# Cross-attention with a routed feed-forward, one batch element per core: the head's order of Q and the scale, and K of group 0 in three pieces

## The chip, the cores and the metric

The kernel runs as one program on the 8 cores of a Trainium2 chip. Each core computes one of the eight batch elements and nothing is exchanged between cores. The metric is the device time in microseconds of the slowest core. A TensorE (PE), a VectorE (DVE), a ScalarE (ACT), a GpSimd (POOL) and a SyncE (SP) work on each core in parallel. Each runs its own instructions in order and waits on semaphores for the others.

## The reference, cut to what matters

```python
def attention(q, k, v, Wq, Wk, Wv, Wo):          # H = 16 heads of Dh = 8 channels
    qh = heads(q @ Wq.T); kh = heads(k @ Wk.T); vh = heads(v @ Wv.T)
    attn = einsum('bhnc,bhlc->bhnl', qh * Dm ** -0.5, kh)
    attn = softmax(attn, axis=2)                 # over the 256 queries n, not the keys
    attn = attn / sum(attn, axis=-1, keepdims=True)   # then over the 512 keys l
    return merge(einsum('bhnl,bhlc->bhnc', attn, vh)) @ Wo.T

x = x + attention(layernorm(x), ctx, ctx, Wq, Wk, Wv, Wo)      # x (8,256,128), ctx (8,512,128)
x = x + ffn(layernorm(x))    # E = 8 experts, H = 32: the top expert of each row, with gelu
```

The first layer norm divides each row of x by its standard deviation. The kernel takes that out of the product: it centres the rows of Wq, projects the raw x, and multiplies Q by `scale`, the factor of each query times the attention's constant.

## The kernel before

**Layout.** Keys lie on the partitions and queries on the free axis, 256 columns. A unit is one head with 128 keys, so there are 16 x 4 = 64 units. Two units share a PSUM bank, which makes 32 banks (`m` in the code), written in a ring of four. Heads go in four groups (`i`), each of four heads (`j`), so group 0 is banks 0 to 7, group 1 banks 8 to 15. A unit takes a scores product on PE (L732), a maximum over the queries on DVE (L514, two units at once, L508 and L512 for the first two), and an exp on ACT with its sum (L624). The sums' reciprocals weigh V (`v_hat`, POOL, L352), and PE sums exps times `v_hat` over keys (L740, "values").

**Precision.** Scores are computed from operands split in a rounded part and a rest. For group 0 the rows of K and Q are laid out four times in a head's 32 rows, and a column of -1 and 0 (`rest_of_k`, `rest_of_q`) turns half of the copies into rests. `k_rows` of group 0 is made by PE's product `project_k0` with `wk_rows` (L656), ACT's rounded copy `hi_k0` (L594) and DVE's `part_k0` (L418). Q of group 0 is PE's product (L681), DVE's multiplication by the scale (`q`, L425), the rounded copy (L427) and the rest (L429). Groups 1 to 3 use `k_all`, the whole K product (L660), whose parts POOL makes (L340 to L345) and SP's DMAs move into `k_rows`.

**The head.** SP loads x, then the key pack in two parts (`KEY_PARTS`: Wk, eleven constant columns and half of the context; the other half), then Wv, and, after a wait for the keys, the feed-forward's weights. ACT's queue loads Wq. `wk_rows` is made from Wk by an ACT copy (L597). PE does 28 warm-up matmuls on constants (L651), transposes x (L666), centres Wq (L670), does three fillers (`keep_busy`), K's first half (L656), the spread of the scale over the partitions (L676, into bank Y), Q (L681, into bank Z), K's second half, and the two halves of the whole K (L660). ACT copies the spread to `scale` (L606), and DVE's `q` reads `scale` and bank Z. POOL makes the scale's power (L312).

**The order behind it.** It is written out by hand. PE, DVE and ACT each run through the banks, and a table `jobs` says after which bank `m` an engine does something else. `project_q1` (L691) is at bank 2 on PE and `make_q1` (L436) at bank 2 on DVE: Q of group 1. POOL turns it into `q_rows` of group 1 (L360 to L365), spreads that over four `q_block` tiles, one for each head (L317), with the parts of the whole Q in between (L327, L331), and then weighs V for the first time (L352). Scores of bank 8 wait for the first of these blocks, bank 9 for the second, 10 for the third and 11 for the fourth (L717). The first values stand behind bank 11 on PE (`VALUES`) and wait for the first `v_hat` (L746). Scores of bank m wait for the exps of bank m - 4 (L718).

Of the kernel before, what the change touches and what calls it, by code (L numbers as in the profile page):

```python
# [4 lines left out]
F32 = mybir.dt.float32  # L5
F32R = mybir.dt.float32r
BF16 = mybir.dt.bfloat16
ALU = mybir.AluOpType
# [4 lines left out]
P = 128  # L13
D = 128
# [30 lines left out]
WARMUPS = 28  # L45
BUSY = {"keys": 3, "normalise": 3, "copy_o_t": 5, "rstd": 8}

PROJECT_Q1 = 2
# [14 lines left out]
KEY_COLS = P + CONSTS + L  # L63
KEY_PARTS = (slice(0, P + CONSTS + L // 2), slice(P + CONSTS + L // 2, KEY_COLS))
# [9 lines left out]
def cross_attention_moe(nc, x, query_in, key_in, value_in, ffn_in, b2_in, out):  # L74

    with ExitStack() as stack:  # L76
# [6 lines left out]
        def sem(name):  # L83
# [10 lines left out]
        wk_t, ctx_t = key_pack[:, 0:P], key_pack[:, P + CONSTS:KEY_COLS]  # L94
# [33 lines left out]
        wk_rows = sb("wk_rows", [P, P])  # L128
# [5 lines left out]
        k_rows = sb("k_rows", [P, GROUPS, L], F32R)  # L134
        q0 = sb("q0", [P, N])
# [53 lines left out]
            "x_loaded queries_loaded keys_loaded rest_of_keys_loaded values_loaded ffn_loaded b2_loaded y0_stored y1_stored "  # L189
            "zero_filled filled ident_ready centre_ready consts_ready v_hat_zeroed ones_filled "  # L190
            "stats_done moments_done scaled_var_ready q_scale_ready x_turned x_t_ready wk_rows_ready wq_centred wq_rows_ready wq_c_ready "
            "scale_spread scale_ready k0_projected k0_hi_ready k0_ready q0_projected q0_made q0_hi_ready q0_ready "
# [22 lines left out]
        def scores_of(u):  # L215

            if u == 1:
                return O[:, 0:N]
            return S[u // PAIR % RING][:, u % PAIR * N:(u % PAIR + 1) * N]

# [178 lines left out]
        def _(dve):  # L399
# [16 lines left out]
            def part_k0(n):  # L416
                dve.wait_ge(s["k0_hi_ready"], n + 1)
                dve.scalar_tensor_tensor(k_rows[:, 0, KEY_HALVES[n]], k0_hi[:, KEY_HALVES[n]].bitcast(F32), rest_of_k,  # L418
                                         (S[2], G)[n][:, 0:L // 2], ALU.mult, ALU.add).then_inc(s["k0_ready"], 1)
# [14 lines left out]
            def make_q1():  # L434
                dve.wait_ge(s["q1_projected"], 1)
                dve.tensor_tensor(q1[:, :], scale[:, :], G[:, 0:N], ALU.mult).then_inc(s["q1_made"], 1)  # L436
# [62 lines left out]
            after(COPY_MERGED, copy_merged)  # L499
            after(PROJECT_Q1, make_q1)  # L500
# [86 lines left out]
        def _(act):  # L587
# [4 lines left out]
            def hi_k0(n):  # L592
                act.wait_ge(s["k0_projected"], n + 1)
                act.activation(k0_hi[:, KEY_HALVES[n]], (S[2], G)[n][:, 0:L // 2], ACT.Copy).then_inc(s["k0_hi_ready"], 1)  # L594
# [12 lines left out]
            hi_k0(1)  # L607
            act.activation(wq_c[:, :], S[1][:, 0:P], ACT.Copy).then_inc(s["wq_c_ready"], 1)
# [3 lines left out]
            act.activation(k_all[:, KEY_HALVES[1]], Z[:, 0:L // 2], ACT.Copy).then_inc(s["k_made"], 1)  # L612
            act.wait_ge(s["first_max_ready"], 1)
            for m in range(BANKS):
# [32 lines left out]
        def _(pe):  # L647
# [7 lines left out]
            def project_k0(n):  # L655
                pe.matmul((S[2], G)[n][:, 0:L // 2], wk_rows[:, :], ctx_t[:, KEY_HALVES[n]], start=True,  # L656
                          stop=True).then_inc(s["k0_projected"], 1)
# [4 lines left out]

            pe.wait_ge(s["x_loaded"], 16)
# [4 lines left out]
            pe.wait_ge(s["queries_loaded"], 16)  # L668
            pe.wait_ge(s["centre_ready"], 1)
            pe.matmul(S[1][:, 0:P], centre[:, :], wq_t[:, :], start=True, stop=True).then_inc(s["wq_centred"], 1)  # L670
            keep_busy(S[3], BUSY["keys"])
            pe.wait_ge(s["wk_rows_ready"], 1)
            project_k0(0)
# [5 lines left out]
            pe.wait_ge(s["x_t_ready"], 1)  # L679
            pe.wait_ge(s["wq_rows_ready"], 1)  # L680
            pe.matmul(Z[:, 0:N], wq_rows[:, 0, :], x_t[:, :], start=True, stop=True).then_inc(s["q0_projected"], 1)  # L681
# [24 lines left out]
            def scores(m):  # L706
                i, half = m // GROUP_BANKS, m // TILES % HALVES
                if i == 0:
                    pe.wait_ge(s["k0_ready"], half + 1)
# [13 lines left out]
                for b in range(PAIR):  # L723
                    i, j, l = of_unit(m * PAIR + b)
# [201 lines left out]
```

## Time and profile before

| What | us |
| --- | --- |
| Median of 3 runs (lowest, highest) | 49.96 (49.93, 50.12) |
| The profiled execution's own time | 49.99 |
| Its span, slowest core (core 0) | 48.2 |
| Spans of the eight cores | 47.7 to 48.2 |
| Granted clock of TensorE, by core | 0.985 to 1.000 |

The span reaches from a core's first instruction to its last. The profiled execution's time is 1.8 above it, which is what lies around the span. A line of the profile has the engine, the line of the code, the tiles written and read (`out<-in`), the shapes and the count. PEld is PE's weight load. `SPq` or `POOLq` is an engine's own instruction queue. A bracket behind a line is the idle time of the engine before it, and who ended it. Lines of the timeline merge instructions of one kind that touch, and then the duration is from the first's start to the last's end.

### The profile page before, as it was taken

The numbers are of one execution on the slowest core, as the hardware profiler recorded it, in microseconds if no ns is written. First come the engines' busy times: TensorE is split into PE (matmuls) and PEld (weight loads), VectorE is DVE, ScalarE is ACT, GpSimd is POOL, SyncE is SP. The second block draws the span as 40 slices with busy tenths as digits, with TensorE's granted clock in tenths as the row PEclk, the third lists the DMA queues.
The fourth block names the chain that finished last, engine by engine and source line by source line (L and its number), as shares of the span: only waits on it lengthen the run. The fifth ranks groups of instructions, "written<-read, shape, count | busy, mean of one in ns | idle before, by whom it ended". The sixth has DMA issues, their size and how long they took to land.

```text
span 48.1 us, 1142 instructions; the slowest of 8 cores (47.7 to 48.2 us)
## 1 busy us (share of the span) xinstructions
PE 42.1 (87%) x346; PEld 28.8 (60%) x346; DVE 34.1 (71%) x98; ACT 36.3 (76%) x150; POOL 19.2 (40%) x48
## 2 busy tenths in 40 slices
PE   3999999789689699999999999699899999977900
PEld 3999895667478544388375454446533388765700
DVE  1033249899999996974997999978957852959420
ACT  0925266499999999999999999999999903609300
POOL 3875800799899892089028620300200000320000
PEclk9999999999999999999999999999999999999996
DMA  0393155002444322342210000000000000000021
GB/s 0 84 283 78 51 149 196 0 0 55 109 107 104 92 49 59 73 95 69 61 27 0 7 14 0 0 0 0 0 0 0 0 0 0 14 0 0 0 62 47
DMA packets 2134, 2.27 MB, mean 47 GB/s; under 512 B 456, under 2 KB 1616, under 8 KB 2128
## 3 DMA queue, kind: packets, MB, share of 16 engines
q1 hardware_dynamic: 1840, 2.06, 17.5%
q10 hardware_dynamic: 288, 0.13, 1.0%
q8 instruction: 3, 0.05, 0.4%
q14 instruction: 3, 0.02, 0.2%
HBM read 1.01 MB, written 0.13 MB: 24 GB/s over the span
## 4 chain that ended last, share of the span: by engine, by line
ACT 44%; PE 22%; issue 18%; DVE 8%; POOLq 2%; POOL 1%; DVEq 0%
ACT expd L624 43%; PE scores L651 7%; PE o_acc L740 2%; PE scores L656 2%; PE scores L732 2%; POOLq L76 2%; DVE neg_max L514 1%; PE mixed_too L676 1%; PE mixed_too L872 1%; DVE q_rows L429 1%; PE mixed L850 1%; PE mixed_too L867 1%; PE general L872 1%; DVE neg_max L508 1%; DVE q L425 1%
## 5 line engine op out<-in xcount | busy, mean ns | idle before, releaser
L624 ACT ACTIVATE expd<-scores,neg_max 128x256 f32<-128x256 f32 x63 | 27.0, 688 | 0.6 <-DVE neg_max L508 0.6
L624 ACT ACTIVATION_READ_ACCUMULATOR expd<-scores,neg_max 128x1 f32 x63 | 21.7, 394 | 0.0
L514 DVE TENSOR_REDUCE neg_max<-scores 128x2 f32<-128x512 f32 x31 | 20.1, 677 | 1.9 <-PE scores L732 1.7
L732 PE MATMUL scores<-q_block,k_rows 128*128 128x256 f32 x56 | 13.2, 325 | 1.6 <-ACT expd L624 1.1
L732 PEld LDWEIGHTS scores<-q_block,k_rows 128*128 128x128 f32 x56 | 8.4, 188 | 7.7 <-issue 7.3
L740 PE MATMUL o_acc<-expd,v_hat 128*32 128x256 f32 x128 | 10.1, 390 | 0.2 <-POOL v_hat L352 0.2
L317 POOL TENSOR_SCALAR q_block<-q_rows,key_pack 128x256 fp32r<-128x256 f32 x12 | 5.6, 478 | 3.1 <-DMA q_rows<-q_parts 3.0
L651 PE MATMUL scores<-const-bfloat16-1.0 128*128 128x128 bf16 x44 | 4.8, 285 | 0.8 <-PEq L919 0.8
L352 POOL TENSOR_TENSOR v_hat<-v_ones,recip_sum 128x72 f32<-128x72 f32 x7 | 2.2, 311 | 7.8 <-DVE recip_sum L456 7.8
L651 PEld LDWEIGHTS scores<-const-bfloat16-1.0 128*128 128x128 bf16 x44 | 4.3, 134 | 0.9 <-issue 0.7
L740 PEld LDWEIGHTS o_acc<-expd,v_hat 128*32 128x32 f32 x128 | 2.9, 108 | 3.1 <-DVE v_hat L484 0.9
L396 POOL TENSOR_TENSOR rstd<-var,minus_half 128x2 f32<-128x2 f32 x1 | 0.7, 705 | 7.4 <-DVE var L548 7.4
L639 ACT ACTIVATE hid<-hid_in,hid_bias 128x128 f32<-128x128 f32 x4 | 1.4, 393 | 1.2 <-DVE hid_in L567 1.2
L590 ACT ACT_TABLE_LOAD x1 | 1.3, 1283 | 1.2 <-PEq L919 1.2
L337 POOL TENSOR_SCALAR q_block<-q_rows,key_pack 128x256 fp32r<-128x256 f32 x2 | 0.9, 479 | 2.9 <-DVE q_rows L429 2.9
L405 DVE BATCH_NORM_STATS2 stats<-x_sb 128x6 f32<-128x128 f32 x2 | 0.5, 284 | 2.1 <-DMA x_sb<-x 2.1
L633 ACT ACTIVATE hid_raw<-scores 128x256 f32<-128x256 f32 x2 | 0.8, 383 | 1.1 <-PE scores L844 1.1
L732 PE MATMUL scores<-q_rows,k_rows 32*128 32x256 f32 x7 | 1.4, 321 | 0.2 <-DVE q_rows L429 0.2
L418 DVE SCALAR_TENSOR_TENSOR k_rows<-k_hi,key_pack,scores 128x256 fp32r<-128x256 f32 x1 | 0.5, 480 | 1.5 <-ACT k_hi L594 1.5
L732 PEld LDWEIGHTS scores<-q_rows,k_rows 32*128 32x128 f32 x7 | 1.0, 182 | 0.7 <-issue 0.6
L702 PE MATMUL o_acc<-wv_t,key_pack 128*128 128x128 f32 x8 | 1.3, 283 | 0.1
L345 POOL TENSOR_TENSOR k_parts<-k_all,k_parts 128x256 fp32r<-128x256 f32 x2 | 1.4, 730 | 0.0
(156 smaller groups left out, 65.8 us busy)
## 6 DMA issues: line engine op xcount, KB each, us to landing
k_rows<-k_parts SPq DMA_DIRECT2D x12, 64.0 KB, 2.0
ffn_pack<-ffn_in SPq DMA_DIRECT2D x1, 401.0 KB, 2.9
q_rows<-q_parts SPq DMA_DIRECT2D x8, 32.0 KB, 2.0
key_pack<-key_in SPq DMA_DIRECT2D x1, 197.5 KB, 2.5
x_sb<-x SPq DMA_DIRECT2D x1, 128.0 KB, 2.4
key_pack<-key_in SPq DMA_DIRECT2D x1, 128.0 KB, 3.9
wq_t<-query_in ACTq DMA_DIRECT2D x1, 64.0 KB, 2.6
wv_t<-value_in SPq DMA_DIRECT2D x1, 64.0 KB, 3.6
```

The source lines that it names most:

```text
L76: with ExitStack() as stack:
L317: pool.tensor_scalar(q_block[:, i - 1, j, :], q_rows[:, i - 1, :].bitcast(F32), of_head[:, j:j + 1], 1.0, ALU.mult, ALU.mult).then_inc(s[f ...
L345: pool.tensor_tensor(k_parts[:, 1, KEY_HALVES[n]], k_all[:, KEY_HALVES[n]], k_parts[:, 0, KEY_HALVES[n]].bitcast(F32), ALU.subtract).then_ ...
L352: pool.tensor_tensor(v_hat[:, half_units(i, half), slot(i)].rearrange("p (j b) c -> p j b c", b=PAIR), v_ones[:, half * PAIR:(half + 1) * ...
L514: dve.tensor_reduce(neg_max[:, m * PAIR:(m + 1) * PAIR], S[m % RING][:, :].rearrange("p (b n) -> p b n", b=PAIR), AX.X, ALU.max, negate=Tr ...
L590: act.activation(warm[:, :], zero[:, :], ACT.Exp)
L624: act.activation(expd[:, u, :], scores_of(u), ACT.Exp, bias=neg_max[:, u:u + 1], scale=1.0, accum_out=sum_of(u)).then_inc(s["exps_done"], 1)
L639: act.activation(hid[:, a, cols], hid_in[:, a, cols], ACT.Gelu, bias=hid_bias[:, a:a + 1], scale=1.0).then_inc(s["gelu_done"], 1)
L651: pe.matmul(bank[:, 0:P], busy, busy, start=True, stop=True)
L702: ins = pe.matmul(O[:, l * P:(l + 1) * P], ctx_t[:, l * P:(l + 1) * P], wv_t[:, :], start=True, stop=True)
L732: ins = pe.matmul(scores_of(m * PAIR + b), k, q, start=True, stop=True)
L740: return pe.matmul(O[j * ROWS:(j + 1) * ROWS, 0:N], v_hat[:, u, :], expd[:, u, :], start=(l == 0 and i in (0, PACKED)), stop=(l == LB - 1 ...
```

## The change

1. The host lays out `wk_rows` and puts it in front of the key pack in the place of Wk, and Wk itself goes to the end. ACT's copy goes away. The key pack comes in three parts: `wk_rows`, the constants and 128 keys (267 columns); the next 128 keys; the other 256 keys with Wk.
2. K of group 0 is made in three pieces of 128, 128 and 256 keys. The first is made in the head, the second behind it. The third is projected on PE behind bank 1, copied by ACT behind the exps of bank 0, and made by DVE behind the maximum of bank 2.
3. On PE the centring of Wq comes before the transposes of x. K's first piece and two fillers follow, then Q, then the spread of the scale.
4. ACT copies raw Q from its bank (`q0_raw`). DVE multiplies it by the spread, which it reads in its bank. `scale` is copied after that.
5. Q of group 1 moves from bank 2 to bank 3 on PE, behind V's first half, and on DVE. It waits for all three pieces of K, as it writes the bank that the third piece is read from. Scores of bank 4 wait for the third piece too. Warm-ups go from 28 to 26.

```diff
-WARMUPS = 28
-BUSY = {"keys": 3, "normalise": 3, "copy_o_t": 5, "rstd": 8}
-PROJECT_Q1 = 2
+WARMUPS = 26
+BUSY = {"keys": 2, "normalise": 3, "copy_o_t": 5, "rstd": 8}
+PROJECT_K0 = 1
+PROJECT_Q1 = 3
-KEY_COLS = P + CONSTS + L
-KEY_PARTS = (slice(0, P + CONSTS + L // 2), slice(P + CONSTS + L // 2, KEY_COLS))
+CTX = P + CONSTS
+KEY_COLS = CTX + L + P
+KEY_PARTS = (slice(0, CTX + P), slice(CTX + P, CTX + L // 2), slice(CTX + L // 2, KEY_COLS))
+K0_PIECES = (slice(0, P), slice(P, L // 2), slice(L // 2, L))
...
+        def k0_bank(n):
+
+            return (S[2][:, 0:P], S[2][:, P:L // 2], G[:, 0:L // 2])[n]
...  SP
-            sp.dma_start(key_pack[:, KEY_PARTS[1]], key_in[:, KEY_PARTS[1]]).then_inc(s["rest_of_keys_loaded"], 16)
+            sp.dma_start(key_pack[:, KEY_PARTS[1]], key_in[:, KEY_PARTS[1]]).then_inc(s["more_keys_loaded"], 16)
+            sp.dma_start(key_pack[:, KEY_PARTS[2]], key_in[:, KEY_PARTS[2]]).then_inc(s["rest_of_keys_loaded"], 16)
...  DVE
-            dve.wait_ge(s["q0_projected"], 1)
-            dve.wait_ge(s["scale_ready"], 1)
-            dve.tensor_tensor(q0[:, :], scale[:, :], Z[:, 0:N], ALU.mult).then_inc(s["q0_made"], 1)
+            dve.wait_ge(s["q0_raw_ready"], 1)
+            dve.wait_ge(s["scale_spread"], 1)
+            dve.tensor_tensor(q0[:, :], q0_raw[:, :], Y[:, 0:N], ALU.mult).then_inc(s["q0_made"], 1)
...
+            after(PROJECT_K0 + 1, part_k0, len(K0_PIECES) - 1)
             after(PROJECT_Q1, make_q1)
...  ACT
-            act.wait_ge(s["keys_loaded"], 16)
-            act.activation(wk_rows[:, :].rearrange("p (j x c) -> p j x c", j=TILES, c=C), by_head(wk_t, 0),
-                           ACT.Copy).then_inc(s["wk_rows_ready"], 1)
             act.wait_ge(s["x_turned"], 1)
             act.activation(x_t[:, :], S[0][:, 0:N], ACT.Copy).then_inc(s["x_t_ready"], 1)
+            hi_k0(0)
...
-            hi_k0(0)
-            act.wait_ge(s["scale_spread"], 1)
+            act.wait_ge(s["q0_projected"], 1)
+            act.activation(q0_raw[:, :], Z[:, 0:N], ACT.Copy).then_inc(s["q0_raw_ready"], 1)
+            act.activation(wq_c[:, :], S[1][:, 0:P], ACT.Copy).then_inc(s["wq_c_ready"], 1)
+            hi_k0(1)
+            act.wait_ge(s["q0_made"], 1)
             act.activation(scale[:, :], Y[:, 0:N], ACT.Copy).then_inc(s["scale_ready"], 1)
-            hi_k0(1)
...
+                if m == PROJECT_K0 - 1:
+                    hi_k0(len(K0_PIECES) - 1)
...  PE
+            pe.wait_ge(s["keys_loaded"], 16)
+            project_k0(0)
             keep_busy(S[3], BUSY["keys"])
-            pe.wait_ge(s["wk_rows_ready"], 1)
-            project_k0(0)
+            pe.wait_ge(s["x_t_ready"], 1)
+            pe.wait_ge(s["wq_rows_ready"], 1)
+            pe.matmul(Z[:, 0:N], wq_rows[:, 0, :], x_t[:, :], start=True, stop=True).then_inc(s["q0_projected"], 1)
             pe.wait_ge(s["q_scale_ready"], 1)
...
+            pe.wait_ge(s["more_keys_loaded"], 16)
+            pe.wait_ge(s["k0_ready"], 1)
+            project_k0(1)
             pe.wait_ge(s["rest_of_keys_loaded"], 16)
-            project_k0(1)
             project_k(0)
-            pe.wait_ge(s["q0_made"], 1)
+            pe.wait_ge(s["q0_raw_ready"], 1)
             project_k(1)
 
             def project_q1():
                 pe.wait_ge(s["wq_rows_ready"], 2)
-                pe.wait_ge(s["k0_ready"], 2)
+                pe.wait_ge(s["k0_ready"], len(K0_PIECES))
...  scores(m)
-                    pe.wait_ge(s["k0_ready"], half + 1)
+                    pe.wait_ge(s["k0_ready"], half * PAIR + 1)
...
+                    if m * PAIR + b == 1:
+                        pe.wait_ge(s["k0_ready"], 2)
...
-            after(PROJECT_Q1, project_q1)
+            after(PROJECT_K0, project_k0, len(K0_PIECES) - 1)
             for half in range(HALVES):
                 after(PROJECT_V[half], project_v, half)
+            after(PROJECT_Q1, project_q1)
```

## Rows read from the trace of the kernel before

**Rows 1.** The page, part 1: busy time, share of the span, instructions.
```profile
PE 42.1 (87%) x346; PEld 28.8 (60%) x346; DVE 34.1 (71%) x98; ACT 36.3 (76%) x150; POOL 19.2 (40%) x48
```
**Rows 2.** The chain of waits, core 0: start, duration, what.
```profile
1.18 3.68 DMA key_pack<-key_in
...
4.88 0.32 ACT wk_rows L597
...
8.58 0.14 issue
...
9.57 8.57 ACT expd L624 x39
```
**Rows 3.** The chain of waits, core 1.
```profile
0.76 3.14 PE scores L651 x28
3.91 0.43 PE scores L666 x2
...
5.08 0.96 PE scores L656 x2
6.04 0.64 PE mixed_too L676 x4
...
7.19 0.43 DVE q L425
...
9.45 2.68 ACT expd L624 x11
```
**Rows 4.** The view of the cores: span and granted clock.
```profile
core 0: 48.2 us, clock 0.988
...
core 6: 47.7 us, clock 1.000
```
**Rows 5.** The chain of waits, core 6.
```profile
9.02 3.10 ACT expd L624 x13
```
**Rows 6.** Windows, core 0: stretch, its length, engines' busy time (instructions), PEclk, DMA share, GB/s.
```profile
16.70:22.55 5.85, 5.83 (x54) 3.61 (x54) 4.35 (x9) 5.85 (x31) 3.63 (x9) 1.00 0.32 76
```
**Rows 7.** The timeline of PE, core 0: start, duration, engine, line, operation.
```profile
12.00 0.70 PE L696 MATMUL general<-x_t,wq_c 128*128 128x256 f32 x2
...
16.72 0.47 PE L732 MATMUL scores<-q_block,k_rows 128*128 128x256 f32 x2 [0.39 <-ACT expd L624]
17.12 0.64 PE L740 MATMUL o_acc<-expd,v_hat 128*32 128x256 f32 x8
```
**Rows 8.** The timeline of DVE, core 0.
```profile
8.49 0.47 DVE L418 SCALAR_TENSOR_TENSOR k_rows<-k_hi,key_pack,general 128x256 fp32r<-128x256 f32 x1
...
9.78 1.28 DVE L514 TENSOR_REDUCE neg_max<-scores 128x2 f32<-128x512 f32 x2
10.98 0.41 DVE L436 TENSOR_TENSOR q<-scale,general 128x256 f32<-128x256 f32 x1
...
22.59 1.29 DVE L514 TENSOR_REDUCE neg_max<-scores 128x2 f32<-128x512 f32 x2 [0.65 <-PE scores L732]
```
**Rows 9.** The timeline of POOL, core 0.
```profile
11.71 0.40 POOL L360 CAST q_hi<-q 128x256 fp32r<-128x256 f32 x1
...
15.99 0.48 POOL L317 TENSOR_SCALAR q_block<-q_rows,key_pack 128x256 fp32r<-128x256 f32 x1
16.43 0.32 POOL L352 TENSOR_TENSOR v_hat<-v_ones,recip_sum 128x72 f32<-128x72 f32 x1
```
**Rows 10.** The timeline of ACT, core 0.
```profile
7.68 0.38 ACT L594 ACTIVATE k_hi<-general 128x256 fp32r<-128x256 f32 x1 [0.48 <-PE general L656]
```
**Rows 11.** The DMA view, core 1: issue, KB, us from issue to landing.
```profile
key_pack<-key_in SPq DMA_DIRECT2D x1, 197.5 KB, 2.6
```
**Rows 12.** Windows of the head, core 0; last two columns: DMA share, GB/s.
```profile
1.50:3.50 2.00, 2.00 (x22) 2.00 (x21) 0.15 (x1) 1.15 (x2) 1.64 (x5) 1.00 1.04 204
3.50:4.25 0.75, 0.75 (x7) 0.75 (x6) 0.72 (x5) 0.00 (x0) 0.00 (x0) 1.00 0.12 22
4.25:5.00 0.75, 0.75 (x6) 0.50 (x5) 0.21 (x2) 0.12 (x1) 0.59 (x1) 1.00 0.69 225
```

More of the change, by code:

```diff
@@ L93, in cross_attention_moe @@
         b2_sb = sb("b2_sb", [E, D])
-        wk_t, ctx_t = key_pack[:, 0:P], key_pack[:, P + CONSTS:KEY_COLS]
+        wk_rows, ctx_t, wk_t = key_pack[:, 0:P], key_pack[:, CTX:CTX + L], key_pack[:, CTX + L:KEY_COLS]
         rest_of_k, rest_of_q, rest_of_q1 = (key_pack[:, P + n:P + n + 1] for n in range(3))
@@ L127, in cross_attention_moe @@
         x_t = sb("x_t", [P, N])
-        wk_rows = sb("wk_rows", [P, P])
         wq_c = sb("wq_c", [P, P])
@@ L134, in cross_attention_moe @@
         k_rows = sb("k_rows", [P, GROUPS, L], F32R)
+        q0_raw = sb("q0_raw", [P, N])
         q0 = sb("q0", [P, N])
@@ L417, in part_k0 @@
                 dve.wait_ge(s["k0_hi_ready"], n + 1)
-                dve.scalar_tensor_tensor(k_rows[:, 0, KEY_HALVES[n]], k0_hi[:, KEY_HALVES[n]].bitcast(F32), rest_of_k,
-                                         (S[2], G)[n][:, 0:L // 2], ALU.mult, ALU.add).then_inc(s["k0_ready"], 1)
+                dve.scalar_tensor_tensor(k_rows[:, 0, K0_PIECES[n]], k0_hi[:, K0_PIECES[n]].bitcast(F32), rest_of_k,
+                                         k0_bank(n), ALU.mult, ALU.add).then_inc(s["k0_ready"], 1)
             dve.wait_ge(s["keys_loaded"], 16)
             part_k0(0)
-            dve.wait_ge(s["q0_projected"], 1)
-            dve.wait_ge(s["scale_ready"], 1)
-            dve.tensor_tensor(q0[:, :], scale[:, :], Z[:, 0:N], ALU.mult).then_inc(s["q0_made"], 1)
+            dve.wait_ge(s["q0_raw_ready"], 1)
+            dve.wait_ge(s["scale_spread"], 1)
+            dve.tensor_tensor(q0[:, :], q0_raw[:, :], Y[:, 0:N], ALU.mult).then_inc(s["q0_made"], 1)
             dve.wait_ge(s["q0_made"], 1)
@@ L435, in make_q1 @@
                 dve.wait_ge(s["q1_projected"], 1)
+                dve.wait_ge(s["scale_ready"], 1)
                 dve.tensor_tensor(q1[:, :], scale[:, :], G[:, 0:N], ALU.mult).then_inc(s["q1_made"], 1)
@@ L593, in hi_k0 @@
                 act.wait_ge(s["k0_projected"], n + 1)
-                act.activation(k0_hi[:, KEY_HALVES[n]], (S[2], G)[n][:, 0:L // 2], ACT.Copy).then_inc(s["k0_hi_ready"], 1)
-            act.wait_ge(s["keys_loaded"], 16)
-            act.activation(wk_rows[:, :].rearrange("p (j x c) -> p j x c", j=TILES, c=C), by_head(wk_t, 0),
-                           ACT.Copy).then_inc(s["wk_rows_ready"], 1)
+                act.activation(k0_hi[:, K0_PIECES[n]], k0_bank(n), ACT.Copy).then_inc(s["k0_hi_ready"], 1)
             act.wait_ge(s["x_turned"], 1)
             act.activation(x_t[:, :], S[0][:, 0:N], ACT.Copy).then_inc(s["x_t_ready"], 1)
+            hi_k0(0)
             act.wait_ge(s["wq_rows_ready"], 1)
@@ L612, in _ @@
             act.activation(k_all[:, KEY_HALVES[1]], Z[:, 0:L // 2], ACT.Copy).then_inc(s["k_made"], 1)
+            act.wait_ge(s["scale_ready"], 1)
             act.wait_ge(s["first_max_ready"], 1)
@@ L655, in project_k0 @@
             def project_k0(n):
-                pe.matmul((S[2], G)[n][:, 0:L // 2], wk_rows[:, :], ctx_t[:, KEY_HALVES[n]], start=True,
-                          stop=True).then_inc(s["k0_projected"], 1)
+                pe.matmul(k0_bank(n), wk_rows, ctx_t[:, K0_PIECES[n]], start=True, stop=True).then_inc(s["k0_projected"], 1)
             def project_k(n):
@@ L661, in project_k @@
                           stop=True).then_inc(s["k_projected"], 1)
+            pe.wait_ge(s["queries_loaded"], 16)
+            pe.wait_ge(s["centre_ready"], 1)
+            pe.matmul(S[1][:, 0:P], centre[:, :], wq_t[:, :], start=True, stop=True).then_inc(s["wq_centred"], 1)
             pe.wait_ge(s["x_loaded"], 16)
@@ L678, in _ @@
             ins.then_inc(s["scale_spread"], 1)
-            pe.wait_ge(s["x_t_ready"], 1)
-            pe.wait_ge(s["wq_rows_ready"], 1)
-            pe.matmul(Z[:, 0:N], wq_rows[:, 0, :], x_t[:, :], start=True, stop=True).then_inc(s["q0_projected"], 1)
+            pe.wait_ge(s["more_keys_loaded"], 16)
+            pe.wait_ge(s["k0_ready"], 1)
+            project_k0(1)
             pe.wait_ge(s["rest_of_keys_loaded"], 16)
-            project_k0(1)
             project_k(0)
-            pe.wait_ge(s["q0_made"], 1)
+            pe.wait_ge(s["q0_raw_ready"], 1)
             project_k(1)
@@ L884, in by_group @@
         return w.T.reshape(D, TILES, GROUPS, C).transpose(0, 2, 1, 3).reshape(D, P)
+    wk = by_group(f("L0_xattn_Wk"))
+    wk_rows = np.broadcast_to(wk[:, 0:ROWS].reshape(D, TILES, 1, C), (D, TILES, PARTS * PARTS, C)).reshape(D, P)
     rests = np.zeros((P, 3), np.float32)
@@ L907, in layout @@
             "query_in": by_group(f("L0_xattn_Wq")),
-            "key_in": np.concatenate([by_group(f("L0_xattn_Wk")), rests, of_head0.reshape(P, TILES), of_head.reshape(P, TILES),
-                                      ctx[b].T], axis=1),
+            "key_in": np.concatenate([wk_rows, rests, of_head0.reshape(P, TILES), of_head.reshape(P, TILES),
+                                      ctx[b].T, wk], axis=1),
             "value_in": f("L0_xattn_Wv").T, "ffn_in": ffn, "b2_in": f("L0_ffn_b2")})
```

10 lines of the change are left out of this document (3 added, 7 removed).

## The prediction

> All times are us. "First exp" is the start of the first `expd` of L624; +x is x us after it, measured on the profiled core 0.
>
> **What bounds the kernel now.** I read the page's head first: PE, DVE and ACT are all busy for 71 to 87% of the span [rows 1], so no share names the limit and the order of the work has to be read. The chain of waits of core 0 comes next [rows 2]: the key load lands at 4.86, ACT copies it into `wk_rows`, PE projects, DVE makes `q`, and at 9.57 the exps start. On core 1 the chain has no DMA [rows 3]: it is TensorE's own queue, warm-ups, transposes, centring, fillers, K, the scale's spread, and `q` at 7.19. So the head has two limits that end close together, the first key part and TensorE's queue.
>
> The view of the cores gives the rest. Core 0 starts its exps at 9.57 and spans 48.2, core 6 at 9.02 and 47.7 [rows 2, 4, 5]. The difference is 38.6 and 38.7. So everything behind the first exp is one rigid block of 38.6, and the slowest core is the one with the last first exp. The change can do two things: move the first exp, and lengthen the block.
>
> Inside the block ACT looks like the bound, but one stretch isn't its own. From 16.70 to 22.55 PE is busy 5.83 of 5.85 [rows 6]. It enters after `scores` bank 11, whose start at 16.72 waited for an exp, and goes straight on with the first values at 17.12 [rows 7]. At its end DVE, which makes the maximum that each exp needs, has idled 0.65 for PE's scores of bank 16, at 22.59 [rows 8]. So whatever delays PE's entry at 16.72 or 17.12 delays the exp of bank 16, and with it the end, by the same amount. What stands right before that entry is POOL: the last `q_block` of group 1 from 15.99 and the first `v_hat` from 16.43 to 16.75 [rows 9].
>
> **The head, part by part.** I take core 1, because there the key part isn't late. The 28 warm-ups take 3.14, 0.112 each [rows 3]. The printed granted clock is 1.00 for all of it, but a 128-column warm-up in 0.112 is 1.1 columns per ns, which is the 1.2 GHz level. Two fewer end 0.22 earlier, at 3.68.
> - The centring goes in front of the transposes; each takes 0.43 [rows 3]. Centring ends at 4.11, the transposes at 4.54. The scale's statistics are ready before both.
> - `wk_rows` comes from the host: the ACT copy (0.32) and its two hand-overs go [rows 2]. K's first piece is 128 columns of the 256 that take 0.96 at this clock [rows 3]: 0.43, ending at 4.97. Two fillers at the warm-ups' 0.112: 5.19.
> - Q's product stands next. It needs `x_t`, a 256-column copy on ACT, 0.38 like `k_hi` [rows 10], from 4.58: ready at 4.96, hidden. It has the shape of the K product, 0.96: ends 6.15.
> - The spread follows on PE, 0.64 [rows 3]: ends 6.79. Meanwhile ACT copies raw Q, 0.38 again: 6.17 to 6.55, hidden under the spread. Before, the copy of the spread into `scale` filled most of the time between the spread's end (6.68) and `q` (7.19); it leaves the path and comes behind `q`, where ACT has time until the first exp.
> - DVE's `q` starts at 6.82 instead of 7.19, and also no longer waits for the 256-column K pass: a 128-column piece is done by then. From `q` to the first exp it is 9.45 - 7.19 = 2.26 [rows 3], unchanged. First exp at 9.08; I take 9.1 for the slowest core, 0.5 before core 0's 9.57.
>
> Bounds of the 9.1: if the tensor clock is at its upper level before Q's product (one of the same form, weights and all, takes 0.70 at 12.00 [rows 7]), Q ends at 5.9, the spread by 6.4, and the first exp is at 8.7; if it stays low through the spread, 0.2 more, 9.3. The key part is the other term. On core 0 it was there at 4.86 [rows 2], on core 1 2.6 after its issue, before 3.9 [rows 11]. Core 0's DMA moved 204 GB/s from 1.50 to 3.50, 408 thousand bytes, then 22 GB/s up to 4.25, then 225 [rows 12]: there is a pause, and x, Wq and the key part (128, 64 and 197.5 KB, 399 thousand bytes) end just where it begins, so stragglers fall behind it. The new part has 267 columns, 133.5 KB, and the three come to 333 thousand bytes, some 0.3 of loading before the pause. So I take the part as landed by 4.5 on every core, which is all that PE's order asks. The fourth key DMA on SP costs one more issue ahead of `wv_t`, and 64 KB more (Wk now comes twice) stand ahead of the last part; by 5.00 the three windows had moved 594 thousand bytes, which is x, Wq, all keys and Wv (581.5 KB, 595 thousand), so at 225 GB/s the last part comes by about 5.3, and its first reader is a product at about 7.0. If it landed only after 7.0, the two `k_all` copies ahead of the exps on ACT would start to push them; by twice 0.38 before 9.1 they have about 0.6 of air.
>
> **The block: what the third piece of K costs.** Two things.
> (a) ACT's `hi_k0(2)` now stands between the exps of bank 0 and bank 1. It costs at most its 0.38 [rows 10], and a copy that follows on a busy ACT overlaps a little: I take 0.3.
> (b) Bank 4 and Q's part 1 both wait for the third piece, and that is made late. On DVE the maxima of banks 1 and 2 start at 9.78 and the next operation at 10.98 [rows 8]: so the third piece starts at +1.41 and takes 0.47 as the 256-column `k_rows` does: ready at +1.88. Its inputs are in time: PE can project it after bank 1, ACT ends its copy at +1.2. PE waits 0.14 for DVE [rows 2], then project_q1 takes 0.70 like the product of the same form at 12.00 [rows 7]: +2.72. `make_q1` on DVE, 0.41 [rows 8]: +3.17. Before, it was made at 10.98 + 0.41, +1.82. On POOL the first operation on it, at 11.71 = +2.14, was held by POOL's own queue (0.32 after q1 was made); it now starts when q1 is there plus the same 0.14 of hand-over: +3.31, so 1.17 later.
> POOL's chain from there to the last `q_block` is its own work, in one order: 11.71 to 16.47. So that `q_block` is ready at 6.90 + 1.17 = +8.07 and `v_hat` at +8.35 [rows 9]. With a hand-over of 0.05 to 0.14 PE's bank 11 then starts at +8.12 to +8.21 instead of +7.15 (16.72), and the first values 0.40 behind it as now. The full PE stretch starts 0.97 to 1.06 later, I take 1.0, and nothing in it is cover, since before the change too DVE was idle for PE at its end. (a) is swallowed by this. The block grows from 38.6 to 39.6. Behind the waiting project_q1 PE also holds the scores of bank 4, and DVE behind `make_q1` their maximum; what ACT loses there comes before the PE stretch and is inside the 1.0 too.
> Bounds of the 1.0: at least 0.3, if the stretch absorbs the late POOL chain; at most 1.3, if q1's whole delay of 1.35 arrives.
>
> **Sum.** 9.1 + 38.6 + 1.0 = 48.7 of span; the profiled execution lay 49.99 - 48.2 = 1.8 above its span: 50.5. It stands at the median of the runs, 49.96, within 0.03. The forecast is 0.5 slower, 1.1%.
>
> **Rivals.**
> A. The late q1 is absorbed: the third piece costs only ACT's 0.3 and the head's gain stays. For it: ACT is busy 5.85 of 5.85 through the PE stretch [rows 6], as a sole bound would be. Against it: the DVE idle for PE at 22.59. Time: 9.1 + 38.6 + 0.3 + 1.8 = 49.8 at most, 49.7 with the overlap: faster. It decides where the POOL chain has over 0.9 of slack to PE.
> B. The head gains more, because the slowest core's clock rises or its keys come earlier than I take: first exp at 8.7, with the block 1.0 longer: 48.3 + 1.8 = 50.1, no change.
> C. The first key part still lands at 4.86 on some core with a low clock: K's piece ends at 5.31, the fillers at 5.52, Q at 6.48, the spread at 7.0, first exp at 9.3: 9.3 + 39.6 + 1.8 = 50.7. For it: the pause may come at a time and not at a count of bytes. The Trainium skill's "DMA: Bandwidth & Descriptors", section "Anatomy of one DMA — SWDGE (gpsimd) path", fits a DMA as 2.0 fixed plus its bytes over 436 GB/s, which makes the part an estimated 0.15 earlier and no more, on this side; core 0 and core 1, 4.86 and before 3.9 for the same bytes, don't agree with one fixed cost.
> D. The change does not do what it says: DVE's `q` waits for the spread or the raw copy as long as before. First exp 9.5, block 39.6: 50.9.
>
> **How the numbers follow.** Forecast 0.55 (50.5); A 0.16; B 0.15; C 0.08; D 0.06. About 0.5% (0.25) is what a measurement can tell from no change. A is faster but for a few hundredths of chance at its edge: faster 0.15. B is same, with a little of A and of the forecast's lower edge: same 0.17. The rest is slower, 0.68. The range leaves out half of A and half of D: 49.7 to 50.9; the forecast's own range, with the first exp from 8.9 to 9.3, is 50.3 to 50.7.
>
> **What would show it.** In the changed kernel: `q` on DVE at 6.8 on the slowest core with the key part landed before 4.5 (head right); `make_q1` ending 3.2 after the first exp and POOL's first operation on it 0.14 later (third piece right); PE starting bank 11 after POOL and not after ACT, at +8.1, and the end 39.6 after the first exp. If the end is 38.9 after it, the step that carries POOL's delay into the PE stretch was wrong and the kernel is faster. If `q` starts after 7.2, the head is wrong.

## The result, and the profile after

All times are us, and "first exp", +x and "block" are used as in the prediction.

| What | before | after |
| --- | --- | --- |
| Median (lowest, highest) | 49.98 (49.93, 50.12) | 50.76 (50.62, 51.15) |
| Profiled execution, its span | 49.99, 48.2 | 50.8, 49.0 |
| First exp, mean of the cores; latest | 9.31; 9.57 | 8.97; 9.37 |
| Block: first exp to the end | 38.55 to 38.71 | 39.58 to 39.71 |

The time after over the time before is 1.0154, with a 95% interval of 1.0114 to 1.0193: slower by 1.5%, 0.8. The forecast was 50.5. The head gained 0.2 on the latest core, the block lost 1.0 on every core. Some executions of most of these kernels take 1.5% more than the fastest or longer; a median counts them, and a ratio leaves them out.

The chain of waits of the changed kernel, core 6, the slowest (start, duration, what):

```profile
0.76 2.93 PE scores L663 x26
3.69 0.53 PE scores L676 x2
4.22 0.43 PE scores L680 x2
4.65 0.43 PE scores L668 x2
5.08 0.21 PE scores L663 x2
5.29 1.05 PE mixed L687 x2
6.34 0.61 PE mixed_too L690 x4
6.98 0.02 DVEq L432
7.05 0.43 DVE q L433
...
11.33 0.68 PE general L704 x2
12.04 0.43 DVE q L445
12.53 0.41 POOL q_hi L368
...
16.83 0.47 POOL q_block L325
17.30 0.24 issue
17.54 0.47 PE scores L747 x2
18.01 0.57 PE o_acc L755 x8
...
23.39 0.70 DVE neg_max L524
24.12 2.30 ACT expd L634 x11
```

Before, core 0's chain ran on ACT from 9.57 without a break for 39 exps [rows 2]. Now it leaves ACT behind the first scores and goes through the third piece of K, `q1` (L445), six steps of POOL and the entry of the first values on PE, and comes back to ACT at 24.12. The page's share of the chain shows the same move: before it was ACT 44% and PE 22%, and now:

```profile
PE 35%; issue 19%; ACT 15%; DVE 14%; POOL 9%; POOLq 2%; DVEq 0%
```

The three hand-overs in the changed kernel's timeline, core 6; its first exp is at 9.37:

```profile
12.53 0.40 POOL L368 CAST q_hi<-q 128x256 fp32r<-128x256 f32 x1 [1.04 <-DVE q L445]
...
16.81 0.48 POOL L325 TENSOR_SCALAR q_block<-q_rows,key_pack 128x256 fp32r<-128x256 f32 x1
17.25 0.31 POOL L360 TENSOR_TENSOR v_hat<-v_ones,recip_sum 128x72 f32<-128x72 f32 x1
...
17.54 0.47 PE L747 MATMUL scores<-q_block,k_rows 128*128 128x256 f32 x2 [0.67 <-POOL q_block L325]
...
23.39 1.29 DVE L524 TENSOR_REDUCE neg_max<-scores 128x2 f32<-128x512 f32 x2 [0.65 <-PE scores L747]
```

POOL's first operation on `q1` now idles 1.04 for DVE; before it had no wait of its own [rows 9]. Its start went from +2.14 to +3.16, the last `q_block`'s end from +6.90 to +7.92, PE's bank 11 from +7.15 to +8.17, and bank 16's maximum from +13.02 to +14.02. It is one shift of 1.0, carried from end to end. PE's bracket at bank 11, which named an exp of ACT before [rows 7], now names POOL on this core and four others, and still ACT on cores 0, 2 and 4. DVE's last bracket is the 0.65 of before [rows 8], at a place 1.0 later.

The key part's landing after the change, from the DMA view, first on core 6, then on core 4 (issue, KB, us from issue to landing):

```profile
key_pack<-key_in SPq DMA_DIRECT2D x1, 133.5 KB, 2.3
```

```profile
key_pack<-key_in SPq DMA_DIRECT2D x1, 133.5 KB, 3.4
```

Over cores 0 to 7 it took 2.4, 2.5, 3.4, 3.8, 3.4, 3.0, 2.3 and 3.6. Before, the part of 197.5 KB took 3.7, 2.6, 3.7, 3.7, 2.5, 3.0, 3.5 and 3.9. It comes earlier on the mean, by 0.3, but on four cores it still lands between 4.6 and 5.0.

### The profile page after: what moved, and what is told of

Its sections match the earlier page's. It is cut to its first block, busy times and chain, and to the rows that moved or that the text cites. A ratio compares the mean times of both kernels' runs of the same rounds, so it can differ in the third digit from the quotient of the medians.

```text
span 49.0 us, 1146 instructions; the slowest of 8 cores (48.2 to 49.0 us)
## 1 busy us (share of the span) xinstructions
PE 41.9 (86%) x345; PEld 28.6 (58%) x345; DVE 34.2 (70%) x99; ACT 36.7 (75%) x151; POOL 19.2 (39%) x48
## 4 chain that ended last, share of the span: by engine, by line
PE 35%; issue 19%; ACT 15%; DVE 14%; POOL 9%; POOLq 2%; DVEq 0%
ACT expd L634 15%; PE scores L747 7%; PE o_acc L755 7%; PE scores L663 6%; DVE neg_max L524 5%; POOL q_block L325 3%; PE mixed L687 2%; POOLq L79 2%; POOL q_rows L373 1%; POOL q_parts L339 1%; PE general L704 1%; PE mixed_too L888 1%; PE mixed_too L690 1%; PE scores L676 1%; DVE q_rows L437 1%
## 5 line engine op out<-in xcount | busy, mean ns | idle before, releaser
L634 ACT ACTIVATION_READ_ACCUMULATOR expd<-scores,neg_max 128x1 f32 x63 | 18.1, 305 | 0.0
## 6 DMA issues: line engine op xcount, KB each, us to landing
key_pack<-key_in SPq DMA_DIRECT2D x1, 133.5 KB, 2.3
```

## The experiments

The forecast's theory, called Q below and in some of the expectations, is that `q1`'s late start pushes POOL's chain and so PE's entry, whatever ACT does. The rivals are A, in which POOL has slack and only ACT's copy in the exp stretch costs, and R for the head, in which putting Q in front of the spread gains nothing. A ratio is to the kernel before on the same chip, which had a median of 50.07 beside experiments 1, 3, 4 and 5, of 49.99 beside 6 to 9, and of 50.15 beside 2 and 10.

**1. `q1` late, and nothing else.** The kernel before, with

```
-PROJECT_Q1 = 2
+PROJECT_Q1 = 4
```

> The kernel before with one number changed: Q of group 1 is projected and made behind bank 4 instead of bank 2. K, the head and the copies on ACT stay as they were. Theory Q (Q of group 1 sets when POOL finishes the last q_block and the first v_hat, and these set when PE enters its full stretch): DVE makes q1 at about 3.0 after the first exp instead of 1.82, POOL's first operation on it moves from 2.14 to about 3.15, PE's bank 11 from 7.15 to about 8.1, and the time from the first exp to the end goes from 38.6 to about 39.5; the first exp stays at 9.0 to 9.6; total about 50.9. Theory A (the slower block comes from the copy that ACT makes between exps and from the maxima that wait for the third piece): nothing of that is here, so the block stays at 38.6 and the time at 50.0.

Measured: 52.67, ratio 1.0390 (1.0333 to 1.0447). Core 5 shows the mechanism; its first exp is at 9.45 (timeline of POOL, then of PE):

```profile
12.82 0.40 POOL L360 CAST q_hi<-q 128x256 fp32r<-128x256 f32 x1 [1.20 <-DVE q L436]
...
17.11 0.48 POOL L317 TENSOR_SCALAR q_block<-q_rows,key_pack 128x256 fp32r<-128x256 f32 x1
...
17.84 0.47 PE L732 MATMUL scores<-q_block,k_rows 128*128 128x256 f32 x2 [0.68 <-ACT expd L624]
```

POOL starts at +3.37, bank 11 at +8.39, and the block is 39.8 to 39.9 on six of the eight cores, 0.3 more than expected. ACT's program is untouched and the third piece stays in the head, so `q1`'s lateness alone does this. The time itself is longer than that block explains, because TensorE's granted clock fell. Windows of core 1 (stretch, length, busy time and count of PE, PEld, DVE, ACT and POOL, then PEclk, DMA share, GB/s):

```profile
14.00:17.00 3.00, 1.73 (x17) 1.46 (x17) 2.46 (x5) 2.81 (x14) 2.90 (x8) 1.00 0.33 79
17.00:24.00 7.00, 6.76 (x40) 2.82 (x40) 3.79 (x8) 4.66 (x22) 3.88 (x9) 0.51 0.29 71
```

For some 7 the clock is at its lower level, in the stretch where PE is the limit: 40 instructions of PE in the window, where core 5 does 60. The block is 42.77 on core 1 and 41.24 on core 4. On cores 0 and 2 the clock was at half too, from about 13 to 17, ahead of that stretch, and their blocks are 39.8 like the others'. So the median of this kernel can't be read as the price of a late `q1`; the blocks of the six cores can.

**2. A smaller dose.** The kernel before, with

```
-PROJECT_Q1 = 2
+PROJECT_Q1 = 3
```

> The kernel before with Q of group 1 behind bank 3 instead of bank 2, and nothing else. This is the small dose. Theory Q: DVE makes q1 0.6 later, at 2.42 after the first exp; POOL's first operation on it at about 2.5 instead of 2.14; PE enters bank 11 at 7.15 as long as POOL's last q_block is ready before it, a margin of about 0.12 to 0.2 in the kernel before; so the block grows from 38.6 by 0.36 less that margin, to 38.8, and the time to 50.2. If the end didn't depend on POOL's chain, 38.6 and 50.0; if it followed q1 with no margin, 39.2 and 50.6.

Measured: 50.56 over five executions, ratio 1.0040 (0.9994 to 1.0085) from two of them, 50.31 and 50.40. The time alone doesn't tell this kernel from the one before; the block does. Timelines of ACT, POOL and PE on core 0:

```profile
9.59 0.47 ACT L624 ACTIVATE expd<-scores,neg_max 128x256 f32<-128x256 f32 x1 [0.63 <-DVE neg_max L508]
...
12.07 0.40 POOL L360 CAST q_hi<-q 128x256 fp32r<-128x256 f32 x1 [0.29 <-DVE q L436]
...
17.10 0.47 PE L732 MATMUL scores<-q_block,k_rows 128*128 128x256 f32 x2 [0.67 <-ACT expd L624]
```

POOL starts at +2.48, bank 11 at +7.51, and the blocks are 38.9 to 39.0. Together with the others this is a straight line:

| Kernel | POOL's first operation on `q1` | bank 11 | block |
| --- | --- | --- | --- |
| before | +2.14 | +7.15 | 38.6 |
| this one | +2.48 | +7.51 | 38.9 |
| after | +3.16 | +8.17 | 39.6 |
| experiment 1, undisturbed cores | +3.37 | +8.39 | 39.8 |

Every 0.1 of delay on POOL is 0.1 of the block, from the first 0.34 on. So POOL's chain had no slack in the kernel before. From the end of POOL's last `q_block` to bank 11 it is 16.72 - 16.47 = 0.25 before [rows 7, 9] and 17.54 - 17.29 = 0.25 after, and the same in experiments 1 and 2.

That doesn't make POOL the only bound of the kernel before. Bank 11 also waits for the exps of bank 7, and the last of these ends 0.21 ahead of it (timeline of ACT, core 0, before):

```profile
15.81 0.70 ACT L624 ACTIVATE expd<-scores,neg_max 128x256 f32<-128x256 f32 x1
```

So two releases come together there: ACT's at 16.51 + 0.21 and POOL's at 16.47 + 0.25 are both 16.72. Its bracket names one of the two and isn't wrong. In experiments 1 and 2 that exp still ends at +6.94, far ahead of bank 11, and the bracket names ACT all the same, on six cores of experiment 1 and on all eight of experiment 2: there it is wrong. The interval from the end of the work to the start tells which case it is.

**3. `q1` freed from the third piece.** The changed kernel, with `q1` projected after bank 2 into `mixed`, where it waits for `k_all` alone. ACT waits for it ahead of bank 4's exps, which is where the tile is used again. ACT's copy, DVE's part and the third piece's place stay.

```
-PROJECT_Q1 = 3
+PROJECT_Q1 = 2
...
-                pe.wait_ge(s["k0_ready"], len(K0_PIECES))
-                pe.matmul(G[:, 0:N], wq_rows[:, 1, :], ...
+                pe.wait_ge(s["k_made"], 1)
+                pe.matmul(Z[:, 0:N], wq_rows[:, 1, :], ...
```

> The changed kernel, with Q of group 1 projected into bank Z instead of the bank of K's third piece, behind bank 2 again and without the wait for the third piece (it waits for the copy of the whole K out of Z, which is there before the first exp). The third piece, its copy between ACT's exps, its fold on DVE behind bank 2 and bank 4's wait for it all stay. Theory Q: q1 made at about 2.2 after the first exp, POOL's first operation on it at 2.35, and the block from the first exp to the end about 38.9, of which 0.3 is ACT's copy; with first exps as in the changed kernel (8.6 to 9.4) about 50.1. Theory A: the block stays at 39.6 and the time at 50.7.

Measured: 50.16, ratio 0.9997 (0.9971 to 1.0023). Timelines of ACT, POOL and PE on core 0:

```profile
9.33 0.47 ACT L636 ACTIVATE expd<-scores,neg_max 128x256 f32<-128x256 f32 x1 [0.92 <-DVE neg_max L518]
...
10.16 0.43 ACT L604 ACTIVATE k_hi<-general 128x256 fp32r<-128x256 f32 x1
...
15.79 0.69 ACT L636 ACTIVATE expd<-scores,neg_max 128x256 f32<-128x256 f32 x1
...
11.55 0.40 POOL L368 CAST q_hi<-q 128x256 fp32r<-128x256 f32 x1
...
15.86 0.48 POOL L325 TENSOR_SCALAR q_block<-q_rows,key_pack 128x256 fp32r<-128x256 f32 x1
...
16.69 0.47 PE L749 MATMUL scores<-q_block,k_rows 128*128 128x256 f32 x2 [0.38 <-ACT expd L636]
```

Bank 11 starts at +7.36 and the blocks are 38.75 to 38.90. ACT's copy is still there at 10.16, between the exps, so of the 1.0 that the block lost, 0.8 is `q1`'s late place, of which its wait for the third piece is the reason. The other 0.2 is the copy. POOL's last `q_block` ends at 16.34, 0.35 ahead of bank 11 and not 0.25, so POOL isn't what holds it here. ACT is: its last exp of bank 7 ends at 16.48, +7.15 (+6.94 before), and bank 11 follows 0.21 behind it, as before. ACT isn't idle between the first exp and that one, so it lost no time to a late third piece there, and the copy is the only work it has more.

**4. The copy taken out of the exps, `q1` left late.** The changed kernel; PE projects the third piece and ACT copies it in the head, DVE's part stays behind bank 2, and `q1` stays at 3.

```
+            hi_k0(2)                       # ACT, ahead of the exps
-                if m == PROJECT_K0 - 1:
-                    hi_k0(len(K0_PIECES) - 1)
+            project_k0(2)                  # PE, in the head
-            after(PROJECT_K0, project_k0, len(K0_PIECES) - 1)
```

> The changed kernel, with the third piece of K projected by PE and copied by ACT in the head, behind the second; DVE's fold of it behind bank 2 and Q of group 1 behind bank 3 stay. It takes ACT's copy out from between the exps and nothing else. Theory Q: the copy was hidden in the 1.0 of the late Q, so the block stays at 39.6 and the time at 50.7. Theory A: the block falls by the copy's 0.3, to 39.3, and the time to 50.4.

Measured: 51.39 over four executions, ratio 1.0136 (1.0100 to 1.0173) from two of them, 50.75 and 50.78. The block is 39.6 to 39.7 on seven cores, as in the changed kernel. With a late `q1` the copy costs nothing on top. A falls with this: ACT lost its extra work, and the block didn't move. On core 5 the clock fell for a stretch here too, and its block is 42.5 (cores' view: span, mean clock):

```profile
core 5: 51.5 us, clock 0.931
core 6: 49.2 us, clock 0.983
```

**5. The whole third piece in the head.** The changed kernel with PE's, ACT's and DVE's parts of it ahead of the exps and `q1` after bank 2 again.

```
-PROJECT_Q1 = 3
+PROJECT_Q1 = 2
+            part_k0(2)                     # DVE, in the head
-            after(PROJECT_K0 + 1, part_k0, len(K0_PIECES) - 1)
...                                         # PE and ACT as in experiment 4
```

> The changed kernel, with all of the third piece in the head: projected and copied as the second, folded by DVE before the first maximum, and Q of group 1 behind bank 2 as in the kernel before. What is left of the change is the head's order, the raw copy of Q, the host's rows of Wk and the three key parts. Both theories: the block is back at 38.6. DVE had 0.28 of idle time before the first maximum and the fold takes 0.4, so the first exp comes up to 0.1 later than in the changed kernel: 8.7 to 9.5. If the head's gain is real, 49.7 to 49.9, faster than before by 0.1 to 0.3; if the changed kernel's head gained nothing for the slowest core, 50.0.

Measured: 49.88, ratio 0.9957 (0.9932 to 0.9982), faster than both kernels. The blocks are 38.48 to 38.65, and the first exps 9.23, 8.77, 8.91, 9.10, 9.15, 9.01, 8.73 and 9.05: the latest is 0.3 earlier than in the kernel before, and nothing is paid for it in the block. That is from one execution of each, and this one was, at 49.59, the quickest of twelve; the timed gain is 0.2. POOL's last `q_block` ends 0.27 to 0.37 ahead of bank 11 and the last exp of bank 7 0.20 to 0.21: with POOL earlier than before, ACT holds bank 11 and the block stays the same. The chain of waits of core 0:

```profile
3.70 0.53 PE scores L675 x2
...
5.30 1.03 PE mixed L686 x2
6.33 0.46 PE mixed_too L689 x4
...
6.88 0.43 DVE q L433
...
9.23 8.46 ACT expd L635 x39
```

It is the unbroken chain of 39 exps on ACT that the kernel before had.

**6. The order of Q and the spread.** Experiment 5 with the old order: the spread first, then Q's product, ACT copies the spread, DVE multiplies the copy by Q's bank.

```
-            act.wait_ge(s["q0_projected"], 1)
-            act.activation(q0_raw[:, :], Z[:, 0:N], ACT.Copy)...
+            act.wait_ge(s["scale_spread"], 1)
+            act.activation(scale[:, :], Y[:, 0:N], ACT.Copy)...
...
-            dve.tensor_tensor(q0[:, :], q0_raw[:, :], Y[:, 0:N], ...
+            dve.tensor_tensor(q0[:, :], scale[:, :], Z[:, 0:N], ...
```

> The version with the whole third piece in the head (a_k3head), with only the order of Q and the scale put back: PE spreads the scale before Q's product, ACT copies the spread, DVE multiplies the copy with Q's bank, nothing is copied raw. Theory P (my step in the head's sum, that the spread's copy leaves the path): DVE's q starts 0.3 to 0.4 later than in a_k3head, so the first exp on the slowest core is at 9.5 to 9.7 and the time 50.1 to 50.2. Theory R (the copy was under Q's product already, since PE ends the product 0.44 after the spread and the copy takes 0.38): q starts within 0.1 of PE's last result as in a_k3head, and the time is 49.8 to 49.9.

Measured: 49.87, ratio 0.9953 (0.9918 to 0.9988), the same as experiment 5. The chain of waits of core 0:

```profile
4.65 0.75 PE scores L664 x2
...
5.61 0.96 PE mixed_too L683 x4
6.57 0.59 PE mixed L688 x2
...
7.18 0.43 DVE q L433
```

`q` starts 0.02 after PE's last result, so on this core, and on core 6, the copy of the spread is fully covered by Q's product. On the other six the copy ends 0.01 to 0.02 ahead of Q's product. Where the chain goes through the copy there (cores 1, 3 and 4), `q` would still have had to wait for the product without it. Theory R held. The first exps are 9.48 on the latest core and 8.84 on the mean, against 9.23 and 8.99 in experiment 5: the latest is worse and the mean better, and the whole is equal. Placing Q in front of the spread, with its raw copy, gains nothing that can be measured.

**7. Two key parts instead of three.** Experiment 5 with

```
-KEY_PARTS = (slice(0, CTX + P), slice(CTX + P, CTX + L // 2), ...
+KEY_PARTS = (slice(0, CTX + L // 2), slice(CTX + L // 2, KEY_COLS))
```

> a_k3head with the key pack in two parts again: the first has the rows of Wk, the constants and 256 keys (197.5 KB), the second the other 256 keys and Wk. PE's order and the pieces of K stay. If the smaller first part is what brings the keys ahead of the pause, they land at 4.7 to 5.1 on half of the cores as in the kernel before (against 3.5 to 4.7), PE's first piece waits for them, and q on those cores starts near 7.0 to 7.2: the first exp on the slowest core 9.4 to 9.6, the time 50.0 to 50.1. If the part's size gives only 0.15, the slowest first exp is within 0.15 of a_k3head's: 49.9.

Measured: 49.97, ratio 0.9962 (0.9930 to 0.9995). K's first piece starts on PE between 4.07 and 4.96 (experiment 5: 4.45 to 4.72), the latest first exp is 9.57, and the mean is 8.99 in both. The first part took 3.1 on the mean of the cores, with 197.5 KB here and with 133.5 KB in experiment 5. The size of the first part isn't worth anything that can be told apart, neither in its landing nor in the time.

**8. One wait moved on ACT.** In experiment 5 ACT has two waits ahead of the first exp, one for the maximum and one for `scale_ready`. Here the second stands ahead of the last `k_all` copy.

```
+            act.wait_ge(s["scale_ready"], 1)
             act.activation(k_all[:, KEY_HALVES[1]], Z[:, 0:L // 2], ACT.Copy)...
-            act.wait_ge(s["scale_ready"], 1)
```

> a_k3head with one wait of ACT moved: that for its own copy of the scale stands ahead of the last copy of the whole K, not ahead of the first exp. In the changed kernel the first maximum ends at 9.27 and the first exp starts at 9.37, where before the change it was 0.03 to 0.04 behind. If the second wait in a row costs ACT's queue that 0.06, the first exp is 2.26 behind DVE's q instead of 2.32, and the time 0.06 less than a_k3head's, 49.8; if not, there is no difference.

Measured: 49.89, ratio 0.9972 (0.9950 to 0.9994). The chain of waits of core 0 (core 1 of this execution started its exps only at 11.39):

```profile
8.98 0.34 DVE neg_max L518
9.32 0.02 issue
9.35 0.90 ACT expd L635 x3
```

From the maximum to the exp it is 0.03 to 0.04 here, and 0.10 in experiment 5 and in the changed kernel, where the exp of 9.37 follows a maximum that ended at 9.27. It is so on all eight cores of both executions. So where the wait that ends last stands behind another one on the queue, it costs 0.06 more, even when the other was met long before. The time doesn't tell the two kernels apart.

**9. The same without the two fillers ahead of Q.**

```
-BUSY = {"keys": 2, ...
+BUSY = {"keys": 0, ...
```

> a_wait without the two fillers between K's first piece and Q's product. On a core whose keys are early and whose tensor clock rises late, PE's queue sets q, and the fillers are 0.21 of it: first exp 0.1 to 0.2 earlier, time 49.6 to 49.7. If the idle gaps that they filled put off the rise of the tensor clock, or the slowest core is one that waits for its keys, nothing is gained: 49.8 or more.

Measured: 49.84, ratio 0.9955 (0.9934 to 0.9976). The first exps spread from 8.14 to 9.50. It is no gain over experiment 5: what the fillers' 0.21 gives on a core is less than the difference between a core whose clock rises early and one whose clock rises late.

**10. Can fillers hold the clock with a late `q1`?** Experiment 1 with

```
-FILL = {8: 3, 9: 8}
+FILL = {7: 12, 8: 3, 9: 8, 10: 12}
```

> b_q1at4 (Q of group 1 behind bank 4) with 12 more fillers on PE behind bank 7 and 12 behind bank 10, where PE had been idle for 1.0 and 0.7 while it waited for POOL's blocks. In b_q1at4 the granted clock of two cores fell to 0.5 in the second of these gaps and stayed there for 6.5, through the full PE stretch, and their block was 41.2 and 42.8 instead of 39.8. Theory F (the clock fell because of PE's idle time there): no core's clock falls in that stretch, the block is 39.8 on all cores, and the time 51.1 to 51.4 in nearly all executions, against 51.8 to 53.5 of b_q1at4. Theory N (the clock falls by itself, whatever PE does): the same share of executions over 51.6 as in b_q1at4.

Measured: 55.02, ratio 1.0945 (1.0900 to 1.0991). The test failed in its aim. The fillers run behind the wait of their bank and not in front of it, so bank 8 starts 0.55 later, bank 11 at +8.80, and the block is 40.2 on the undisturbed cores. The clock fell on cores 1, 4 and 5 all the same, and on core 1 between 11 and 12, a stretch with PE busy all of it:

```profile
10.00:11.00 1.00, 1.00 (x6) 0.76 (x6) 0.95 (x2) 1.00 (x6) 1.00 (x2) 1.00 0.10 25
11.00:12.00 1.00, 1.00 (x3) 0.38 (x2) 0.69 (x1) 1.00 (x7) 0.05 (x1) 0.59 0.45 107
12.00:14.00 2.00, 2.00 (x7) 1.56 (x7) 1.23 (x3) 1.72 (x9) 1.18 (x3) 0.50 0.41 98
```

All six executions took 54.7 or more, so the fillers made it worse, and theory F, by which they would hold the clock, isn't borne out. As they didn't fill the gaps that they were meant for, it isn't refuted either. What makes the clock fall stays open.

## Why the prediction held, and where its steps missed

- **The rigid block and its loss, right.** Forecast 39.6, measured 39.6 to 39.7 on all eight cores. The end is 1.0 later behind the first exp because the full PE stretch starts 1.0 later, and DVE waits 0.65 for PE at its end as before. Experiments 1 to 4 show that `q1` is the cause and ACT's copy is not.
- **The third piece of K, right in its parts.** The forecast had `q1` made at +3.17 and POOL's first operation on it at +3.31; they came at +3.09 and +3.16. Bank 11, forecast +8.12 to +8.21, came at +8.17.
- **POOL's delay and its margin: two terms mis-sized, which cancel by luck.** I had POOL 1.17 later and let 0.12 to 0.2 of it be absorbed ahead of bank 11, by a hand-over of 0.05 to 0.14. POOL was 1.02 later, since DVE's hand-over is 0.07 and not 0.14, and `q1` was made 0.08 earlier. The hand-over from POOL to PE is 0.25, in the kernel before too, and the margin is nothing. I had read the bracket of ACT in [rows 7] as a sign of slack on POOL; ACT and POOL release that bank at the same moment. The smaller dose of experiment 2 is what shows it.
- **ACT's copy: swallowed, right.** Experiment 4 shows it. With `q1` free it costs 0.2 (experiment 3), where the forecast had 0.3.
- **"It leaves the path": wrong.** This is the step on the spread's copy, which was to bring `q` from 7.19 to 6.82. On core 6 `q` started at 7.05. In [rows 3] the spread ends at 6.68 and `q` starts at 7.19, and I put the time between down to the copy. But the kernel before has Q's product in it (timeline of PE, core 1):

```profile
6.50 0.60 PE L681 MATMUL mixed<-x_t,wq_rows 128*128 128x256 f32 x2
```

  That ends at 7.10, after the copy of 0.38 that started at 6.70. So the copy was covered already, by 0.02. And the move has a price, which the sum held but the comparison with the old order did not: Q's product took 0.42 behind the spread, from 6.68 to 7.10. In its new place on core 6 it takes 1.05, at the pace of TensorE's lower level. Experiment 6 shows the two orders as equal.
- **The head's sum: 9.1, measured 9.37; four small terms.** Centring took 0.53 and not 0.43. That isn't the price of standing first behind the warm-ups, as the transposes of [rows 3] stood there too and took 0.43; the cause of this 0.1 is open. Q's product took 1.05 and not 0.96. The hand-over from the spread to `q` was 0.10 and not 0.03, behind two waits (the DVEq row of L432), and that from the maximum to the exp 0.10 and not 0.03, behind two waits on ACT (experiment 8). Together 0.33; the spread, 0.61 for 0.64, gives back 0.03. The sum's 9.08 becomes 9.38. This is what lies between 50.5 and 50.76: the head gave 0.2 on the latest core and not the forecast 0.5. On core 5, whose first exp came at 9.22, the new place of the centring shows: it had to wait for `wq_t`, which landed at 3.91, and took 0.79. What the head's gain comes from isn't shown. Experiments 6 and 7 take the order of Q and the size of the first part out of it; the host's `wk_rows`, the smaller first piece of K and the fewer warm-ups and fillers weren't tried apart.
- **"I take the part as landed by 4.5 on every core": wrong.** In the profiled execution it was there by 4.5 on four of eight. On core 4 PE's first piece then takes 0.72 on the chain instead of 0.43. This didn't set the time: on the four late cores Q's product took 0.49 to 0.60, the clock being up by then, and 1.05 on core 6, whose keys came early. The last part, forecast for 5.3, came at 5.8 to 6.6, still ahead of its reader.
- **The rivals.** A is out: the block is 39.6, not 38.9. B was half there: three cores had their first exp at 8.75 or earlier, but not the slowest. D is out: `q` started between 6.25 and 7.05 over the cores, before between 6.76 and 7.30. C's event, keys behind the pause, happened, but not on the core that set the end; its 50.7 is near the measured time by a cause that wasn't at work there. It also has the spread at 7.0, where its own terms, 6.48 and 0.64, give 7.12 and so 50.8. On its bytes, the runs show a part of the same 133.5 KB taking 2.3 on core 6 and 3.8 on core 3. From the fit in the Trainium skill's "DMA: Bandwidth & Descriptors", section "Anatomy of one DMA — SWDGE (gpsimd) path", 2.0 plus the bytes over 436 GB/s, an estimate for this part is 2.3, and 0.15 less than for one of 197.5 KB. The fastest core shows that 2.3, and the others up to 1.5 more; between the two kernels the mean came 0.3 earlier, and between experiments 7 and 5, with the same two sizes, it didn't move.

## What to carry to other kernels

When an operation is split and a part of it is moved out of the head, look for every later wait that counts all of the pieces: here `q1` waited for the third piece for no reason but the bank it shared, and that cost 0.8 of a 1.0 loss. Judge slack by the interval from each producer's end to the consumer's start, compared between kernels, and not by the name in the bracket alone: two releases can come together, and then a delay of either counts in full while a gain on one is worth nothing. A small dose of delay is the cheapest proof of it. Before crediting the removal of a step from the path, look at what else ends behind it in the same gap, and price a moved product by the clock of the stretch it moves into.

## What the runs showed of the hardware

- TensorE's granted clock fell to half on single cores in the middle of a kernel, on cores 1 and 4 of experiment 1, on core 5 of experiment 4, and on cores 1, 4 and 5 of experiment 10, and added 1.1 to 4.0 to their blocks. All three kernels hold `q1` late; so does the changed kernel, and in its five executions no core's mean clock was under 0.983. Where it fell and rose again ahead of the full PE stretch it added nothing (cores 0 and 2 of experiment 1). In the 3.00 before the fall PE was busy 1.73 on core 1 of experiment 1; on core 6 of the same execution it was busy 1.82 and the clock stayed. In experiment 10 it fell while PE was busy. The cause stays open.
- The rise at the start comes at a different moment on each core: Q's product, at one place in the order, took 1.05 on core 6 of the changed kernel, 0.49 on cores 2, 3 and 7, and 0.60 to 0.70 on the others. So which core is the slowest is decided there as much as by the loads.
- Two waits in a row on an engine's queue cost 0.06 to 0.07 where the one that ends last is the second, even when the first was met before: on ACT 0.10 in place of 0.03 (experiment 8). DVE's `q` has two waits in every kernel. On core 6 of the changed kernel, where the last to end is the second, it started 0.10 behind the spread; on cores 0 and 6 of experiment 6, where it is the first, it started 0.02 behind Q's product.
- From the end of the work to the start of PE's bank 11 it was 0.25 where POOL's `q_block` released it (before, after, experiments 1, 2 and 4) and 0.20 to 0.21 where ACT's exp did (experiments 3 and 5).
- Loading has a pause around 3.5 to 4.25 in the changed kernel too, with 333 thousand bytes asked for instead of 399: 14 GB/s from 3.50 to 4.25 on core 6, against 22 before [rows 12], after 372 thousand bytes moved (186 GB/s for 2.00) and not 408. In these two kernels it came at one time and not at one count of bytes; why it comes isn't known.
